# The first beats of a four-layer stage moved up behind the last down product, one layer norm split in two, and the transposes, add and stores of the last expert stage moved

### Which function is being tuned?

```
# four layers, on 4 sequences-groups of 2048 rows; x = layernorm(h)
for i in range(4):
    h1 = layernorm(x) * ln1_g[i] + ln1_b[i]
    q = softmax(h1 @ Wq[i] * s, over the 8 features of a head)
    k = softmax(h1 @ Wk[i] * s, over the rows)
    v = h1 @ Wv[i]
    x = x + (q @ (k.T @ v)) @ Wo[i] + bo[i]
    h2 = layernorm(x) * ln2_g[i] + ln2_b[i]
    x = x + gelu(h2 @ W1[i] + b1[i]) @ W2[i] + b2[i]
h = h + x
# second mixture of experts, x = layernorm(h)
score, idx = top_k(x @ Wg.T + bg, 2);  c = softmax(score)
for e in range(8):
    y = relu(x @ W1[e].T + b1[e]) @ W2[e].T + b2[e]
    out += c[e] * y          # c[e] is 0 where e is not chosen
h = h + out
```

### Which lines change?

Seven edits, in the program's order:

- first expert stage: `first_norms(2)` moves on DVE from behind step 29 to behind step 27
- the seam: PE no longer waits for all 32 weigh steps ahead of beat 0. Its queries and values of job 0 wait for 31 of them, its transposes of the keys for all
- the transposes of Rest for quarter 3 move on PE from behind xa to behind the queries and values of beat 0; DVE's add of them moves into its beat 0, behind `queries_shift`
- the norm of quarter 3 is split: `norm_centre` (moments and subtraction) stands in DVE's beat 0 ahead of `keys_max(1)`, `norm_scale` (root and multiplication) in beat 1 ahead of `keys_max(2)`; `first_norms(3)` stands in beat 2 behind `queries_shift`
- ACT loads the Exp table ahead of the stage, and again only in beats that used Gelu
- second expert stage: `turn_stream(1, 2)` and `(1, 3)` move on PE from behind the down products of steps 6 and 7 to behind the up products of steps 10 and 11, their copies on ACT from behind step 9 to behind step 11; `turn_back(1, 0)` and the gate product change places and share a pair of banks; DVE's `mixed(1, 0)` moves ahead of `routed(1, 1)`
- the last store's four transfers: two stay on SP, two are issued by ACT

```diff
--- before.py
+++ after.py
@@ -147,13 +147,12 @@
             beside(("tail", "down"))
         if batch[-1] == 5:
             beside(("tail", "yt"))
-        if batch[-1] == 7:
+        if batch[-1] == 9:
             beside(("xm", 1, 2), ("xm", 1, 3))
-        if batch[-1] == 9:
-            beside(("gate", 1, 1))
+            beside(("at", 1, 0), ("gate", 1, 1))
         if batch[-1] == 13:
             beside(("ct", 1, 2), ("ct", 1, 3))
-        if batch[-1] in (9, 17, 25):
+        if batch[-1] in (17, 25):
             beside(("at", 1, (batch[-1] - 9) // E))
     put("at", (1, 3, 6))
     return plan.at
@@ -514,10 +513,10 @@
                                  gate_rows[st.m, st.g, h * E + st.e].partition_broadcast(D)).then_inc(
                                      wb_in[st.t % RING], 16)
 
-            def store(g):
+            def store(g, halves=(0, 1)):
 
                 taken(sp, ("at", 1, g))
-                for h in range(2):
+                for h in halves:
                     for jb in range(2):
                         dst = out[4 * g + 2 * h + jb].rearrange("(j p) d -> p j d", p=P)
                         src = gsl(Hs, g).rearrange("p (b j k d) -> p b j k d", b=2, j=2, k=2)[:, jb, :, h, :]
@@ -536,7 +535,7 @@
             sp.wait_ge(down_made, STEPS)
             expert_weights(1)
             all_gates(1)
-            store(3)
+            store(3, (0,))
             sp.wait_ge(out_done, 16 * B)
 
 
@@ -845,7 +844,8 @@
                     ac.preload_act_table(ACT.Gelu)
                     hidden_out(feed)
                 if now:
-                    ac.preload_act_table(ACT.Exp)
+                    if feed:
+                        ac.preload_act_table(ACT.Exp)
                     values_out(now)
                     queries_exp(now)
                     l1_reused(act, "ctx", now)
@@ -887,13 +888,19 @@
                     tail_hidden(Job(JOBS - 1))
                 if n == 5:
                     tail_out(Job(JOBS - 1))
-                if n == 9:
+                if n == 11:
                     turned_out(1, 2)
                     turned_out(1, 3)
                 if n == 13:
                     tanh_gap(1, 1)
                 if n == 15:
                     weights_out(1, 1)
+
+            taken(act, ("at", 1, 3))
+            for jb in range(2):
+                dst = out[4 * 3 + 2 + jb].rearrange("(j p) d -> p j d", p=P)
+                src = gsl(Hs, 3).rearrange("p (b j k d) -> p b j k d", b=2, j=2, k=2)[:, jb, :, 1, :]
+                act.dma_start(dst, src).then_inc(out_done, 16)
 
 
         @block.vector
@@ -1032,9 +1039,7 @@
                 step.settle()
                 return root(step, v, y, z, w)
 
-            def layernorm(k, part, src, dst, eps=EPS):
-
-
+            def norm_centre(k, part, src):
 
                 lo, n = span(part)
                 moments(src, lo, n, means_ready)
@@ -1042,10 +1047,18 @@
                 dve.wait_ge(means_ready, mean_count(k, part))
                 ve.tensor_tensor(usl(Cen, part), usl(src, part), wide(mom[:, lo:lo + n, 1], n),
                                  ALU.subtract).then_inc(cen_ready, 1)
+
+            def norm_scale(k, part, dst, eps=EPS):
+
+                n = span(part)[1]
                 r = inv_sqrt(part, eps)
-
                 dve.wait_ge(cen_ready, mean_count(k, part))
                 ve.tensor_tensor(usl(dst, part), usl(Cen, part), wide(r, n), ALU.mult).then_inc(xn_ready, 1)
+
+            def layernorm(k, part, src, dst, eps=EPS):
+
+                norm_centre(k, part, src)
+                norm_scale(k, part, dst, eps)
 
             def operand_norm(u):
 
@@ -1273,9 +1286,8 @@
                     mixed(0, 2)
                     taken(dve, ("at", 0, 2))
                     layernorm(4, 2, Hs, Xs)
-                if n == 29:
+                if n == 27:
                     first_norms(2)
-            mixed(0, 3)
 
             kstep, qstep = Chain(dve, keys_step), Chain(dve, queries_step)
 
@@ -1405,6 +1417,10 @@
                     centre(old, 0, old.ring, old.done)
                 if now:
                     queries_shift(now)
+                if t == 0:
+                    mixed(0, 3)
+                if t == 2:
+                    first_norms(3)
                 if old:
                     scaled(old, 0, old.done)
                 if attn:
@@ -1414,6 +1430,11 @@
                     queries_inverse(now)
                     queries_norm(now)
                     context_out(now)
+                if t == 0:
+                    taken(dve, ("at", 0, 3))
+                    norm_centre(4, 3, Hs)
+                if t == 1:
+                    norm_scale(4, 3, Xs)
                 if job_at(t + 1, 0):
                     keys_max(job_at(t + 1, 0))
                 if now:
@@ -1426,12 +1447,7 @@
                         finished(feed.g)
 
             dve.wait_ge(bo_ready, 1)
-            beat(0)
-            taken(dve, ("at", 0, 3))
-            layernorm(4, 3, Hs, Xs)
-            beat(1)
-            first_norms(3)
-            for t in range(2, JOBS):
+            for t in range(JOBS):
                 beat(t)
             step.settle()
             layernorm(5, 0, Hs, Xn)
@@ -1453,11 +1469,10 @@
                     step.settle()
                     layernorm(5, 1, Hs, Xn)
                 if n == 9:
+                    mixed(1, 0)
                     routed(1, 1)
                 if n == 11:
                     route_weights(1, 1)
-                if n == 9:
-                    mixed(1, 0)
                 if n == 17:
                     mixed(1, 1)
                 if n == 25:
@@ -1761,7 +1776,7 @@
 
                 dst = l1_free(t, "q"), l1_free(t, "v")
                 if job.n == 0:
-                    taken(pe, ("at", 0, 3))
+                    pe.wait_ge(down_read, STEPS - 1)
                 w = wqvo[:, job.layer, 0:2, :].rearrange("p w d -> p (w d)")
                 for j in range(4):
                     for h, what in enumerate(("q", "v")):
@@ -1841,8 +1856,8 @@
                 if now:
                     pe.wait_ge(normed[0], now.done)
                     turn(t, "xa", gsl(Xn, now.g))
-                    if t == 0:
-                        turn_back(0, 3)
+                if t == 1:
+                    taken(pe, ("at", 0, 3))
                 if feed:
                     pe.wait_ge(normed[1], feed.done)
                     turn(t, "xf", gsl(Xn, feed.g))
@@ -1863,6 +1878,9 @@
                     feed_up(t, feed)
                 if now:
                     queries_values(t, now)
+                    if t == 0:
+                        turn_back(0, 3)
+                        pe.wait_ge(down_read, STEPS)
                     l1_taken(pe, "k", now)
                     turn(t, "kt", Ke[:, now.g, :])
                 if feed:
@@ -1871,7 +1889,6 @@
             pe.wait_ge(l1w_in, L1_WEIGHTS * 16)
             pe.wait_ge(wk_scaled, 1)
 
-            pe.wait_ge(down_read, STEPS)
             taken(pe, ("at", 0, 2))
             def tail_rows(job):
 
@@ -1930,6 +1947,9 @@
                 n = batch[-1]
                 if n + 1 < STEPS:
                     up(1, BATCHES[i + 1])
+                if n == 9:
+                    turn_stream(1, 2)
+                    turn_stream(1, 3)
                 down(1, batch)
                 if n == 0:
                     turn_weights(1, 0)
@@ -1939,12 +1959,9 @@
                     tail_down(tail)
                 if n == 5:
                     tail_back()
-                if n == 7:
-                    turn_stream(1, 2)
-                    turn_stream(1, 3)
                 if n == 9:
+                    turn_back(1, 0)
                     gate(1, 1)
-                    turn_back(1, 0)
                 if n == 13:
                     turn_weights(1, 1)
                 if n == 17:
```

### What did one profiled run look like?

The page is one execution under the profiler, slowest core; times in us unless marked ns, Lnnn a source line. Parts: engine busy times, 40 slices in busy tenths (PEclk is TensorE's granted clock), DMA queues, the critical chain, the costliest instruction groups (busy, mean ns, idle before and its releaser), DMA issues.

```text
span 560.0 us, 8932 instructions
## 1 busy us (share of the span) xinstructions
PE 504.8 (90%) x3126; PEld 265.8 (47%) x3126; DVE 389.4 (70%) x954; ACT 369.9 (66%) x616; POOL 63.9 (11%) x82
## 2 busy tenths in 40 slices
PE   1998989999999999658999999999879998999995
PEld 0566686445433333445656655665543434333331
DVE  5868687876635756578999999999873375433444
ACT  0366736857567663448999999899847755576651
POOL 3000000400000000011432342233110000000000
PEclk9977988999999999779999999999999999999999
DMA  6930110322112221300000000000001312223221
GB/s 198 259 52 0 36 24 0 103 53 76 62 60 74 75 77 38 113 0 2 1 2 2 2 1 1 2 1 1 2 2 32 123 37 77 57 80 86 85 76 38
DMA packets 26300, 28.14 MB, mean 50 GB/s; under 512 B 11184, under 2 KB 16848, under 8 KB 26192
## 3 DMA queue, kind: packets, MB, share of 16 engines
q1 hardware_dynamic: 23952, 26.98, 16.6%
q10 hardware_dynamic: 2304, 0.58, 0.7%
HBM read 26.24 MB, written 1.31 MB: 49 GB/s over the span
## 4 chain that ended last, share of the span: by engine, by line
PE 69%; DVE 13%; ACT 11%; issue 3%; DMA 2%; SPq 1%; DVEq 0%; ACTq 0%
PE banks L1643 19%; PE banks L1655 18%; ACT Hd L821 6%; PE banks L1757 5%; PE banks L1835 4%; PE banks L1778 3%; PE banks L1814 3%; PE banks L1826 3%; DMA Ph<-in_itok 2%; PE banks L1479 2%; PE banks L1791 2%; PE banks L1566 1%; DVE Mm L1342 1%; DVE mom L976 1%; PE banks L1802 1%
## 5 line engine op out<-in xcount | busy, mean ns | idle before, releaser
L723 ACT ACTIVATE Hd<-banks,b1all 128x512 f32<-128x512 f32 x128 | 76.3, 702 | 38.8 <-PE banks L1643 38.7
L723 ACT ACTIVATE Ph<-banks,b1all 128x512 f32<-128x512 f32 x128 | 75.7, 703 | 30.2 <-PE banks L1643 30.2
L1201 DVE SCALAR_TENSOR_TENSOR Tmp<-banks,b2col,Wb 128x512 f32<-128x512 f32 x56 | 42.0, 750 | 76.0 <-PE banks L1655 74.9
L1643 PE MATMUL banks<-XT,w1m 64*128 64x512 f32 x256 | 62.2, 620 | 2.4 <-DVE Hs L1212 2.4
L1643 PE MATMUL banks<-Ph,w1m 64*128 64x512 f32 x256 | 61.6, 619 | 0.3 <-ACT Ph L709 0.3
L1655 PE MATMUL banks<-Hd,w2m 128*64 128x512 f32 x256 | 58.9, 599 | 0.0
L1655 PE MATMUL banks<-Ph,w2m 128*64 128x512 f32 x256 | 58.4, 598 | 0.0
L593 POOL TENSOR_TENSOR l1stat<-l1stat,power 128x8 f32<-128x8 f32 x28 | 46.2, 1649 | 2.3
L1643 PEld LDWEIGHTS banks<-XT,w1m 64*128 64x128 f32 x256 | 26.2, 190 | 31.7 <-issue 24.7
L1205 DVE TENSOR_TENSOR Rest<-Rest,Tmp 128x512 f32<-128x512 f32 x56 | 38.8, 692 | 1.9
L1643 PEld LDWEIGHTS banks<-Ph,w1m 64*128 64x128 f32 x256 | 25.9, 190 | 28.1 <-issue 24.5
(11 more groups left out here) (223 smaller groups left out, 861.1 us busy)
## 6 DMA issues: line engine op xcount, KB each, us to landing
Wb<-gate_rows SPq DMA_DIRECT2D x128, 128.0 KB, 2.9
Ph<-in_x SPq DMA_DIRECT2D x4, 512.0 KB, 9.1
Ph<-in_itok SPq DMA_DIRECT2D x4, 384.0 KB, 9.9
w1m<-in_w1e SPq DMA_DIRECT2D x1, 1028.0 KB, 18.7
w2m<-in_w2e SPq DMA_DIRECT2D x2, 512.0 KB, 13.9
w1m<-in_w1e SPq DMA_DIRECT2D x1, 1024.0 KB, 5.6
out<-Hs SPq DMA_DIRECT2D x16, 64.0 KB, 1.9
Hd<-in_w1all SPq DMA_DIRECT2D x1, 512.0 KB, 15.0
```

The costliest lines, as they stand in the source:

```text
L723: read(ac.activation(hidden_of(st)[:, k // 2, k % 2, :], ps(key)[:, :], func, bias=b1all[:, st.m, st.e, k // 2:k // 2 + 1]), key)
L1201: ve.scalar_tensor_tensor(dst, bank[st.down_bank][:, :], b2, Wb[:, st.t % RING, :], ALU.add, ALU.mult).then_inc(down_read, 1)
L1643: made(te.matmul(dst[:, :], w1m[hs, st.e, k // 2 * P:(k // 2 + 1) * P], operand[hs, gslice(st.g)], start=True, stop=True), key)
```

### What were the times without the change?

| | |
|---|---|
| median of 3 runs | 555.56 us (555.02 to 558.47) |
| the profiled execution: time, span | 561.76 us, 560.0 us |
| mean granted PE clock | 0.965 |
| busy, share of the span: PE, DVE, ACT, POOL | 90%, 70%, 66%, 11% |
| first expert stage ends (last down product) | 222.75 us |
| four-layer stage, beats 0, 1, 2, 3 begin | 226.35, 233.88, 247.70, 260.72 us |
| last down product of the second expert stage ends | 553.3 us |

### What was predicted before the run?

It took PE, busy 90% of the span, as the bound, through its idle and slow time. Beats -4.2, clock -1.0, last stage -3.7 and end -0.9 sum to -9.8 us, forecasting 545.8 us; range 541.8 to 550.5.

### Faster or slower?

Run time went down by 1.3%.

The changed kernel took 550.27 us (median of 4 runs, 547.61 to 552.42), the kernel before 557.01 us (4 runs, the three shown above and one more, 555.02 to 558.51): ratio 0.9872, 95% interval 0.9838 to 0.9906. That is 6.7 us less.

A forecast was written before the change was run, and what follows sets the result against it.

The forecast's parts named there:

- Seam, -3.60: Between last down product and beat 0: PE's wait for all 32 weigh steps goes, -3.60 us.
- The cover for `first_norms(2)`: Behind weigh 27, the norm's 2.91 us fit DVE's 4.01 us wait for PE, 1.10 us left.
- Beat 0, -0.17: Start of four-layer stage: the second Exp table load disappears, only 0.17 us of it on the path.
- Beat 1, -2.53: Ahead of `attended_out(0)`: 2.84 us lost to the whole norm go, 0.31 returns through `norm_centre`; -2.53 us.
- the trade at `norm_scale`: Beat 2: attend(1) comes 1.58 us later, but `first_norms(3)` no longer delays `attended_out(1)`; even, -0.08 us.
- +2.1 for `first_norms(3)`: Behind `queries_shift(2)`, this norm makes PE wait for DVE at beat 3's start: +2.1 us, 2.2 with what follows.
- The clock, -1.0: Early beats: one fewer of three 3.5 us stretches at PE's 1.2 GHz; -1.0 us, from +1.7 to -3.5.
- the first rival: Early beats: two or more low-clock stretches beyond those assumed, clock +1.7 to +3.4, total 548.5 to 550.2 us; chance 0.13.
- The fourth rival: Slower than before: clock falls in beat 3 or 4 at the new wait, steady beats run at 1.2 GHz; chance 0.03.
- Last stage, -3.7: Last expert stage: PE's waits of 1.29 us for the norm and 2.43 us for Hs go; -3.72 us.
- The third rival: Last expert stage keeps its time, shared banks making up products wait; 3.7 us back, 549.5 us; chance 0.06.
- End, -0.9: Program end: two of SP's four output transfers, issued in 1.92 us, go to ScalarE; -0.9 us, 0 to -0.96.

The follow-up runs named there:

- e11: Changed kernel with `first_norms(2)` back behind step 29, as in the kernel before; 553.70 us (one run).
- e10: Changed kernel with the Exp table loads where the kernel before has them; 551.14 us (one run).
- e4: Changed kernel with `first_norms(3)` at the end of DVE's beat 1 and the last quarter's norm whole behind `mix_out(0)`; 545.91 us, ratio 0.9791 to the kernel before.
- e3: Changed kernel with `first_norms(3)` moved on DVE to the end of beat 1, behind `mix_out(1)`; 546.19 us, ratio 0.980 to the kernel before.
- e5: Changed kernel plus four extra PE products, results unread, placed where PE would stand idle; 546.91 us, ratio 0.9841 to the kernel before.
- e1: Kernel before with only the moves in the last expert stage; 552.47 us, ratio 0.9913 to the kernel before.
- e8: Kernel before with one edit: DVE's `mixed(1, 0)` ahead of the second routing in the last expert stage; 555.64 us (one run).
- e7: Kernel before with only the last store split between SP and ACT; 555.55 us (one run).

### Why was the prediction right, and where not?

It was right in sign, and inside the range by 0.2 us. By the same terms the -9.8 came out near -6.9 (beats -2.2, last stage -4.1, end -0.6). Another 1.4 us of the miss of 4.5 is the base: I took 6.2 off the profiled execution from three runs with a median of 555.56, which with one more became 557.01. Runs of the changed kernel lie between 547.6 and 555.2 us, so that the median fell inside the range by 0.2 is luck as much as forecast.

- Seam, -3.60: -3.67. The cover for `first_norms(2)` was 1.10 forecast and 0.97 measured. By e11 the lifted wait gives all of this term, and the norm's move shortens only beat 0.
- Beat 0, -0.17 and a share of the clock: it went from 7.53 to 6.20, -1.33. The stretch at 227.0 left it entirely. With the table loads where they were (e10) the beat takes 6.63, so 0.43 is the early load, and the other 0.9 is in the main that stretch.
- Beat 1, -2.53: 13.82 to 11.27, -2.55. The number was right by luck, and its reason only in part: e4 shows 1.4 for the split. The other 1.1 is the low stretch in this beat, which is gone; e4, with the norm where the kernel before has it, takes 12.69. A window of the kernel before in its beat 1 has the stretch:

```profile
234.00:237.50 3.50, 3.50 (x22) 2.19 (x22) 2.13 (x4) 1.52 (x3) 0.00 (x0) 0.52 0.00 0
```

- Beat 2, the trade at `norm_scale` and +2.1 for `first_norms(3)`: the new wait stands where it was put, for what it was said to be, 2.08 us in the row and 2.3 in e3. Beat 2 is 16.63 us long, not 15.1. Of the 1.5 more, 1.2 is the second low stretch: e11 has the same order and not that stretch, and takes 15.42.
- **The clock, -1.0: this is the step that failed.** I counted "one stretch fewer". There are as many, moved from beats 0 and 1 to beats 2 and 3, where they cost more. The two that left were worth about 0.9 and 1.1 (the two items above); the two that came cost 1.2 in beat 2 (e11) and 1.56 to 1.75 in beat 3, behind the very wait that the change makes (e5, e3). That makes the term about +0.9 and not -1.0. Of the 3.0 us by which the beats missed, 1.9 are this, 1.1 the split, and the rest cancels. It went the way of the first rival (chance 0.13), whose holes of 2 to 3 us straight behind each other are what the rows show; but there was one stretch more than I had assumed, not two, and the time came to the upper end of its 548.5 to 550.2 only together with the split's 1.1 and the base. The fourth rival's fall of the clock behind the new wait came too, but lasted a third of a beat and reached no steady one.
- Last stage, -3.7: -4.09, by e1 -4.11. The hole for Hs was 2.43 forecast and 2.42 in e8; the rest is the 1.29 and 0.4 in smaller pieces. The third rival falls: DVE had read the bank by 461.70, and no up product waited. The further 1.2 us at the stage's entry were in no term.
- End, -0.9: -0.57 in e7. The issue halved as forecast; the 0.4 by which the wait for the landing grew was left out. The measured 0.57 lies between my term and the near zero that the Trainium skill led to (DMA: Bandwidth & Descriptors, Issuing engines are not separate DMA queues).
- The Exp table: e10 says 0.43 for its early place in the changed kernel, 0.17 forecast from the row of before, where more of the load had cover. The next ACT instruction came 1.30 us behind the load's start once more. The Trainium skill's 2.66 us for a switch (ScalarE: Activation LUTs, What ACT_TABLE_LOAD costs) is not seen here either.
- Beat 3 was to begin 33 us behind the seam and surely before 36: 34.03. It was to take 10.92 us and took 12.67.

Left open: the last 0.3 us of beat 2, what the split is worth by beat 4 with the clock equal, and why the clock falls at the entry of the last stage in the kernels with the old seam and not in those with the new one.

### What carries over to other kernels?

A long job on an in-order engine should be put where that engine waits for others and nobody waits for what stands behind it: moving `first_norms(3)` from 30.99 to about 23.7 us behind the seam on DVE was worth 4.0 us, more than the 2.2 of all the change's edits in the beats. When holes are closed on a chain of short dependent steps, price each stretch at the lower clock by the wait behind it. About 3.5 us of it cost 1.6 in beat 3, where PE led, and 1.2 in beat 2, where DVE waited 1.85 us for PE; two of them together cost 0.7 in e3, where DVE was busy meanwhile, and one alone cost about 0.2 at the start of beat 2 (e5) and in beat 1 of e11.

Compare two executions stage by stage from a common event; here 5.9 us of a 14.1 us difference in span lay ahead of anything that the change could reach. And before calling a difference chance, list the kernels that show it: the 1.2 us at the entry of the last stage look like chance between two kernels, and follow the seam over eleven.
